# Half of the product delta·x·B moves from GpSimd to VectorE in a Mamba + MoE layer

### What is the reference?

```python
xn = _layernorm(x)
x = x + mamba(xn) + ffn(xn)

# mamba, for each token t
h = exp(delta * A) * h + delta * B * x_in       # 512 channels x 16 states
y = sum over states of h * C  +  D * x_in
out = (y * silu(z)) @ out_proj_w.T

# ffn: one shared expert, and 8 of 32 routed ones
down = (silu(x @ Wg + bg) * (x @ Wu + bu)) @ Wd + bd
```

### What was edited?

The second of the two multiplies of `make_u` (channel blocks 2 and 3) is made on VectorE, one step ahead, between the second scan of a step and the work that follows it. GpSimd makes blocks 0 and 1 as before. Each half has a semaphore of its own, and whatever waited for both halves waits for both semaphores.

```diff
-            decay u scan turned y h_last yz z_tanh s_tanh s_act yzT y_in0 y_in1 dd0 dd1 x_res part
+            decay u u_back scan turned y h_last yz z_tanh s_tanh s_act yzT y_in0 y_in1 dd0 dd1 x_res part
@@ load_brow (SyncE)
-                    sp.wait_ge(S["u"], 2 * (n - BROWS) + 2)
+                    sp.wait_ge(S["u"], n - BROWS + 1)
+                    sp.wait_ge(S["u_back"], n - BROWS + 1)
@@ load_dd (SyncE)
-                sp.wait_ge(S["u"], 2 * NS * (c - 1))
+                sp.wait_ge(S["u"], NS * (c - 1))
+                sp.wait_ge(S["u_back"], NS * (c - 1))
@@ make_u (GpSimd)
-                for part in range(2):
-                    two = slice(2 * part, 2 * part + 2)
-                    if n >= 2:
-                        pool.wait_ge(S["scan"], G * (n - 2) + 2 * part + 2)
-                    pool.tensor_tensor(u[n % 2][:, two, :], du[c % 2][:, two, :],
-                                       brow[:, n % BROWS, :].rearrange("p (o t) -> p o t", o=1).broadcast_to([P, 2, T]),
-                                       ALU.mult).then_inc(S["u"], 1)
+                if n >= 2:
+                    pool.wait_ge(S["scan"], G * (n - 2) + 2)
+                pool.tensor_tensor(u[n % 2][:, 0:2, :], du[c % 2][:, 0:2, :],
+                                   brow[:, n % BROWS, :].rearrange("p (o t) -> p o t", o=1).broadcast_to([P, 2, T]),
+                                   ALU.mult).then_inc(S["u"], 1)
@@ VectorE
+            def make_u(n):
+                c = n // NS
+                if n % NS == 0 and c >= 2:
+                    dve.wait_ge(S[f"dd{c % 2}"], 32 * (c // 2))
+                dve.wait_ge(s_brow[n % BROWS], 16 * (n // BROWS + 1))
+                if n >= 2:
+                    dve.wait_ge(S["scan"], G * (n - 2) + G)
+                dve.tensor_tensor(u[n % 2][:, 2:4, :], du[c % 2][:, 2:4, :],
+                                  brow[:, n % BROWS, :].rearrange("p (o t) -> p o t", o=1).broadcast_to([P, 2, T]),
+                                  ALU.mult).then_inc(S["u_back"], 1)
+
             def scan(n, g):
...
-                dve.wait_ge(S["u"], 2 * n + g // 2 + 1)
+                dve.wait_ge(S["u"] if g < 2 else S["u_back"], n + 1)
@@ the loop of VectorE
+            dve.wait_ge(S["dt_fill"], G * CHUNKS)
+            dve.wait_ge(S["bc_fill"], CHUNKS)
+            make_u(0)
             for n in range(STEPS):
                 for g in range(G):
                     scan(n, g)
+                    if g == 1 and n + 1 < STEPS:
+                        make_u(n + 1)
```

### Where does the old version spend its time?

How to read it: one execution, slowest core, us unless ns; L and a number is a source line. 1 busy time by engine, 2 the same in 40 slices (tenths; PEclk the granted TensorE clock), 3 DMA queues, 4 the chain that set the end, 5 groups by cost and what they waited for, 6 DMA issues and landing times.

```text
span 1920.1 us, 25116 instructions
## 1 busy us (share of the span) xinstructions
PE 1526.2 (79%) x6792; PEld 1082.9 (56%) x6792; DVE 1362.8 (71%) x1827; ACT 828.8 (43%) x1537; POOL 1424.4 (74%) x893
## 2 busy tenths in 40 slices
PE   6940588989849998898899899898978988986546
PEld 6720345545427666666666676676756666764324
DVE  5330066676548897788688788888877887888986
ACT  1110246666535554454445455454544544544221
POOL 2000777777768999889888998999988899889332
PEclk9955588898869999999999999999989999996767
DMA  9999735555367788688687778868776886864440
GB/s 320 298 294 307 261 126 211 185 188 220 134 193 166 175 172 188 146 190 202 120 208 148 188 156 198 197 150 203 153 182 146 198 205 137 198 122 121 156 151 23
DMA packets 339750, 352.14 MB, mean 183 GB/s; under 512 B 110326, under 2 KB 283515, under 8 KB 335260
## 3 DMA queue, kind: packets, MB, share of 16 engines
q1 hardware_dynamic: 281244, 270.68, 48.4%
q0 software_dynamic: 58368, 79.86, 22.5%
HBM read 185.44 MB, written 164.99 MB: 183 GB/s over the span
## 4 chain that ended last, share of the span: by engine, by line
PE 38%; SPq 14%; issue 13%; POOL 13%; DVE 10%; DMA 8%; ACT 4%; DVEq 0%; ACTq 0%; POOLq 0%
SPq L316 8%; PE banks L1203 7%; POOL acc_d L538 7%; PE banks L1126 7%; DMA acc_d<-moe,slot_id 5%; POOL wide L527 5%; PE banks L1179 4%; DVE wide L944 4%; DVE late L955 3%; PE banks L1212 3%; PE banks L1136 3%; PE banks L1252 2%; PE banks L1201 2%; PE banks L1259 2%; PE banks L1116 1%
## 5 line engine op out<-in xcount | busy, mean ns | idle before, releaser
L527 POOL TENSOR_TENSOR wide<-dd,brow 128x1024 f32<-128x1024 f32 x256 | 657.3, 2861 | 93.8 <-DVE wide L944 87.7
L538 POOL DMA_INDIRECT acc_d<-moe,slot_id x320 | 500.8, 1565 | 110.6 <-issue 73.1
L1179 PE MATMUL banks<-ident,wide 128*128 128x128 f32 x2048 | 330.6, 289 | 153.5 <-DVE late L955 153.0
L514 POOL DMA_INDIRECT xs_d<-moe,slot_of x256 | 270.7, 1057 | 241.0 <-DMA xs_d<-moe 155.9
L681 ACT ACTIVATE banks<-dd,a_neg 128x512 f32<-128x512 f32 x512 | 350.1, 691 | 114.2 <-DVE wide L944 113.6
L1179 PEld LDWEIGHTS banks<-ident,wide 128*128 128x128 f32 x2048 | 257.3, 149 | 249.2 <-DVE wide L944 174.2
L944 DVE TENSOR_TENSOR_SCAN wide<-banks,wide 128x512 f32<-128x512 f32 x256 | 310.9, 1216 | 91.3 <-ACT banks L681 72.3
L955 DVE SCALAR_TENSOR_TENSOR late<-banks,bc_all,late 128x512 f32<-128x512 f32 x512 | 371.6, 726 | 1.2 <-PE banks L1179 1.0
L944 DVE TENSOR_TENSOR_SCAN wide<-banks,h_last,wide 128x512 f32<-128x512 f32 x256 | 326.7, 1276 | 63.0 <-ACT banks L681 42.2
L1203 PE MATMUL banks<-moe 128*128 128x256 f32 x1280 | 369.2, 412 | 0.0
L1203 PEld LDWEIGHTS banks<-moe 128*128 128x128 f32 x1280 | 220.7, 192 | 59.4 <-issue 1.8
(11 more groups left out here) (137 smaller groups left out, 1683.8 us busy)
## 6 DMA issues: line engine op xcount, KB each, us to landing
xs_d<-moe SPq DMA_DIRECT2D x16, 2890.0 KB, 28.6
moe<-xs_d SPq DMA_DIRECT2D x160, 256.0 KB, 3.8
moe<-in_w_gu SPq DMA_DIRECT2D x160, 256.0 KB
brow<-b_rows_d SPq DMA_DIRECT2D x128, 256.0 KB, 4.3
moe<-in_w_dn SPq DMA_DIRECT2D x160, 128.0 KB
y_first_d<-late SPq DMA_DIRECT2D x32, 256.0 KB, 2.8
late<-y_first_d SPq DMA_DIRECT2D x8, 1024.0 KB, 8.1
moe<-acc_d SPq DMA_DIRECT2D x16, 512.0 KB, 4.9
```

The source lines that it names most:

```text
L514: pool.indirect_dma_start(out=xs_d[:, :], out_offset=bass.IndirectOffsetOnAxis(ap=slot_of[:, t, k:k + 1], axis=0), in_=xrow[:, t, :], in_o ...
L527: pool.tensor_tensor(u[n % 2][:, two, :], du[c % 2][:, two, :], brow[:, n % BROWS, :].rearrange("p (o t) -> p o t", o=1).broadcast_to([P, ...
L538: pool.indirect_dma_start(out=acc_d[i][:, :], out_offset=bass.IndirectOffsetOnAxis(ap=slot_id[:, j % 4, i, half:half + 1], axis=0), in_=ys ...
L1179: mm = pe.transpose(bank(2 + tt % 2)[:, g * P:(g + 1) * P], h[n % 2][:, g, tt * P:(tt + 1) * P], ident[:, :])
```

### How fast was the old version?

| | |
|---|---|
| time, median of 3 runs | 1912.21 us (1899.28 to 1916.37) |
| the profiled execution: its own time, and its span | 1921.87 us, 1920.1 us |
| PE busy | 1526.2 us, 79% |
| POOL busy | 1424.4 us, 74% |
| DVE busy | 1362.8 us, 71% |
| ACT busy | 828.8 us, 43% |
| POOL's multiplies (L527), 256 | 657.3 us |
| POOL's scatter-adds (L538), 320 | 500.8 us |
| DVE's scans (L944), 512 | 637.6 us |

### What was predicted before the run?

VectorE was taken to become the fullest engine in the scan loop. About 17 us from longer steps and some 5 us in the last steps were added to the time before, giving 1935 us, between 1860 and 1995.

### What happened to the run time?

Run time went up by 2.5%.

The changed kernel takes 1955.2 us (1951.41 to 1959.67), where the kernel before took 1906.88 us beside it: a ratio of 1.0247, 95% interval 1.0208 to 1.0286. It is slower, by 48.3 us. The profiled execution took 1958.2 us, its span 1956.4 us.

The account below looks back on a forecast made before the run.

Parts of the forecast that it names:

- That it would be slower, and why: Whole kernel: VectorE becomes the fullest engine and the time is 1935 us; chance of slower by over 1%: 0.45.
- VectorE busy 10.1 us of a step: Scan loop: VectorE needs 8.6 + 1.1 + 0.4 = 10.1 us a step, 0.1 us overlapping its neighbour.
- A VectorE multiply waits for a running GpSimd multiply: Scan loop: VectorE's new multiplies wait for GpSimd's, as an add took 2.94 us against 1.23 us alone.
- 0.4 us of waiting a step: Scan loop: 28% of VectorE's multiply starts meet a GpSimd multiply with 1.46 us left on average.
- VectorE kept 95% full: Scan loop: VectorE kept as full as GpSimd was, so a step takes 10.6 us, about 17 us over 128 steps.
- The decay waits go: Scan loop: GpSimd's crowding ends, scatter-adds go out sooner, and ScalarE and the decay wait less; no separate size.
- 5 us more in the last steps: Last steps: some 5 us more, because both multiplies are released by the same scan.
- The way to 1860 us, if the multiplies seldom met: Scan loop: decay waits vanish too, a step falls to 9.7/0.96 = 10.1 us; faster by over 1% had chance 0.30.

### Why was the prediction right, and what it mis-sized?

The main cause: the change fills VectorE. Before it, VectorE was busy 81% of the scan loop; its half of the multiply brings 1.2 us of work a step and, on the mean, 0.5 us of waiting for GpSimd's own multiplies, and VectorE becomes the fullest engine at 93%. Relieving GpSimd alone (no engine making the moved half) gained 66.6 us, a ratio of 0.965 to the kernel before; making that half on VectorE, with GpSimd's own multiply moved out of its way, took 82.4 us back on the same chip (60.3 us with GpSimd's own half left out instead); and the waits cost another 29.3 us, measured by moving only GpSimd's multiply to another time, which took the kernel from 1953.69 to 1924.41 us on one chip. So with nearly no waits the change loses 0.8%, and with them it loses 2.4%. The larger price is the added work: it gives back about the whole of GpSimd's relief, and the waits come on top.

What is not shown is whether the added work costs by its length or by its place: it stands ahead of VectorE's adds to y, for which TensorE's transposes wait, and no run moved it. The transposes' waits for these adds, from 700 to 1700 us, were 52.3 us with VectorE's half left out, 67.1 us with GpSimd's half left out, and 92.8 us with the whole change.

**That it would be slower, and why: right, with some luck in the margin.** The forecast was 1935 us, between 1860 and 1995, because VectorE would become the fullest engine; it was 1955.2 us. The forecast rise was 23 us (from 1912 us), the measured one 48.3 us. Of the 23 us, 17 came from a step of 10.1/0.95 = 10.63 us set against a step before of 10.5 us. That step, by its count of scans, was 1000/94.5 = 10.58 us, and against it the same sum gives only 0.05 us a step, some 6 us.

**VectorE busy 10.1 us of a step: right.** It was counted as 8.6 us plus 1.1 us of multiply plus 0.4 us of waiting. After the change VectorE is busy 929.62 us of the 1,000 us from 700 to 1700, in which it makes 91.5 steps: 10.16 us each.

**A VectorE multiply waits for a running GpSimd multiply: right, and read from a single place of the trace before.** There an add of two tiles in SBUF took 2.94 us against 1.23 us alone, and ended 1.08 us after GpSimd's multiply. In the trace after, all 23 VectorE multiplies of over 1.25 us end 1.09 us after a GpSimd multiply, where one alone takes 1.20 us. The Trainium skill, page "SBUF — State Buffer", section "Who interferes with whom", states that a VectorE instruction with two SBUF inputs contends with a GpSimd instruction that reads SBUF. The Trainium skill, same page, section "SBUF: two separate sides", adds that the one that starts first holds the shared ports for its whole instruction, while the other waits. The trace agrees, by the 1.09 us, with the one addition below.

**0.4 us of waiting a step: close in size (0.5 us), wrong in make-up.** The estimate took 28% of the multiplies to meet one GpSimd multiply, with half of it left. Of the 128, only 23 were longer than 1.25 us, 18%, and they held 66.7 us above 1.2 us each: 2.9 us for one that waited. Fifteen of them took over 3 us and held 60.3 us of that. The reason is that GpSimd often makes two or more such instructions in a row (in 14 of the 23), and VectorE does not come in between. Nor does all of the waiting count: taking away 67.8 us of it, by moving GpSimd's multiply, gained 29.3 us. The worst case, timeline of the changed kernel near 1095 us (start, duration, instruction; idle before). L937 is VectorE's new multiply and L966 its add to y, L527 and L547 are GpSimd's multiplies, and L1195 is TensorE's transposes:

```profile
1094.70 1.84 POOL L547 TENSOR_TENSOR late<-late 128x512 f32<-128x512 f32 x1
1095.22 8.22 DVE L937 TENSOR_TENSOR wide<-dd,brow 128x1024 f32<-128x1024 f32 x1
1095.94 2.91 POOL L527 TENSOR_TENSOR wide<-dd,brow 128x1024 f32<-128x1024 f32 x1
1098.25 1.81 POOL L547 TENSOR_TENSOR late<-late 128x512 f32<-128x512 f32 x1
1099.47 2.88 POOL L527 TENSOR_TENSOR wide<-dd,brow 128x1024 f32<-128x1024 f32 x1
1103.37 0.74 DVE L966 SCALAR_TENSOR_TENSOR late<-banks,bc_all,late 128x512 f32<-128x512 f32 x1
...
1104.25 1.09 PE L1195 MATMUL banks<-ident,wide 128*128 128x128 f32 x4 [6.93 <-DVE late L966]
```

Four GpSimd instructions run until 1102.35, three of them started after VectorE's, and VectorE's ends 1.09 us later. TensorE's transposes wait 6.93 us.

**VectorE kept 95% full: the term that was mis-sized.** The forecast divided VectorE's 10.1 us by 95%, the share to which GpSimd had been occupied before (busy and issue gaps). VectorE reached 929.62/1000 = 93%, and 10.16/0.93 = 10.93 us a step, where the forecast had 10.6. At 95% the same work would have been 10.16/0.95 = 10.69 us: 0.23 us a step or 30 us over 128 steps, more than the 20 us by which the forecast was low. The long waits stop TensorE too: its transposes waited for VectorE's add to y 92.8 us between 700 and 1700 us, where they had waited 62.1 us before. Whether the same waiting, spread evenly, would cost less is not shown.

**The decay waits go: right.** VectorE's scans waited 81.3 us for ScalarE's decay (the exp that each of them needs) between 700 and 1700 us before, and 13.4 us after; GpSimd's scatter-adds, which had waited 21.2 us for ScalarE's weighing, now wait 237.6 us. With VectorE full this did not make the kernel faster.

**5 us more in the last steps: wrong, in reason and sign.** The forecast added it because there both multiplies are released by the same scan. They are, but VectorE's comes first and GpSimd's does the waiting. The first 15 of the last 16 steps took 159.9 us after the change and 165.9 us before it, 6 us less. Timeline of the changed kernel near 1807 us:

```profile
1807.51 1.19 DVE L937 TENSOR_TENSOR wide<-dd,brow 128x1024 f32<-128x1024 f32 x1
1807.73 3.18 POOL L527 TENSOR_TENSOR wide<-dd,brow 128x1024 f32<-128x1024 f32 x1 [8.59 <-DVE wide L955]
```

**The way to 1860 us, if the multiplies seldom met: it did not come.** With GpSimd's multiply moved so that the two seldom met (1.22 us a multiply) the kernel took 1924.4 us, and with GpSimd's remaining half left out altogether its ratio to the kernel before was still 0.997. The forecast's case for this had VectorE's step fall to 9.7/0.96 = 10.1 us. Its 9.7 us was right and its 96% was not: with the multiplies moved apart VectorE was busy 898.18 us of 1,000 us in 93.5 steps, 9.6 us each, but only 90% of the time, and a step took 10.7 us. The rest was VectorE waiting for other engines. That kernel, 700 to 1700 us, busy time of each engine:

```profile
core 0: us, PE busy (x) PEld busy (x) DVE busy (x) ACT busy (x) POOL busy (x), PEclk, DMA share, GB/s
700.00:1700.00 1000.00, 883.88 (x4385) 653.42 (x4384) 898.18 (x1033) 480.11 (x936) 682.19 (x384) 0.97 0.77 174
```

### What carries over to other kernels?

Before moving elementwise work from a crowded engine to one that looks four fifths busy, add the moved work to the receiver's busy time per step: if the receiver becomes the fullest engine, the relief can be paid back, here 66.6 us gained against 60 to 82 us. Between VectorE and GpSimd, count the waits as well: two multiplies that each read two SBUF tiles hardly overlapped here (VectorE's, 1.20 us alone, ended 1.09 us after GpSimd's), and a cheap remedy is to place GpSimd's right behind VectorE's, which gave back 29.3 us. Watch the longest instances of a group, not its median: VectorE's multiply had a median of 1.20 us and a longest of 8.2 us.

### What did the runs show of the hardware that was not expected?

- VectorE's waiting multiply was not let in between GpSimd instructions that ran one behind another: it took 8.22 us while three GpSimd instructions that had started after it went first.
- Scatter-adds do not hold up VectorE's multiply, but are held up by it. In the trace of the changed kernel the 39 that started while a multiply of 1.2 us was running took 2.14 us on the mean, the others 1.59 us, and all 39 ended 1.42 to 1.54 us after the multiply. The other way round, 49 multiplies started while a scatter-add was running, and none that met no GpSimd multiply took over 1.23 us. One pair, the changed kernel (L538 is the scatter-add, L937 VectorE's multiply):

```profile
1199.78 1.20 DVE L937 TENSOR_TENSOR wide<-dd,brow 128x1024 f32<-128x1024 f32 x1
1200.32 2.10 POOL L538 DMA_INDIRECT acc_d<-moe,slot_id  x1 [0.30 <-issue]
```

- GpSimd's multiply (L527) shows 2.94 us when it follows another instruction at once, but 2.35 us when GpSimd had been waiting (medians of 230 and 26 in the kernel before). The difference is an overlap of records: in the changed kernel a scatter-add that ends at 1218.09 us is followed by a multiply that starts at 1217.55 us. From the end of the one to the end of the other it is 2.4 us there, so the change took about 2.4 us of GpSimd's time a step (an estimate), not the 2.92 us that the group's mean says.

```profile
1216.54 1.55 POOL L538 DMA_INDIRECT acc_d<-moe,slot_id  x1 [0.30 <-issue]
1217.55 2.94 POOL L527 TENSOR_TENSOR wide<-dd,brow 128x1024 f32<-128x1024 f32 x1
```

- The kernel before took 1935.95 us on one chip and 1907 to 1910 us on the others. The kernel with GpSimd's multiply moved went with it (1951.74 and 1924.41 us), and its ratio to before stayed at 1.007 and 1.008. The slower chip lost its time ahead of the scan loop: the first scan of that kernel started at 577.0 us there and at 553.9 us on the other chip, and the loop took 1341.2 and 1349.6 us.
